# A macaron block with a state-space scan: half of each state's output scaled on ScalarE and added by an accumulating DMA, and the value projection in float32

**Profile.** How to read it: one execution, slowest core, us unless ns; L and a number is a source line. 1 busy time by engine, 2 the same in 40 slices (tenths; PEclk the granted TensorE clock), 3 DMA queues, 4 the chain that set the end, 5 groups by cost and what they waited for, 6 DMA issues and landing times. The chain is left out here.

```text
span 4708.3 us, 62495 instructions
## 1 busy us (share of the span) xinstructions
PE 4042.5 (86%) x17664; PEld 2490.8 (53%) x17664; DVE 4483.4 (95%) x5729; ACT 2977.6 (63%) x4899; POOL 3513.1 (75%) x2188
## 2 busy tenths in 40 slices
PE   5788988988988888988888888988988888988966
PEld 3455555555555555555555555555555555555544
DVE  1899999999999999999999999999999999999995
ACT  3566766656766666766666666666766666766653
POOL 2777787777887787777777777777877777877773
PEclk8799999999999999999999999999999999999978
DMA  1011111111110111110111110111110111110110
GB/s 67 27 41 46 50 50 37 41 50 46 50 50 28 51 50 46 50 51 28 50 46 49 51 46 32 50 46 51 50 46 32 50 46 50 50 46 32 41 41 23
DMA packets 73416, 210.50 MB, mean 45 GB/s; under 512 B 6273, under 2 KB 6529, under 8 KB 72642
## 3 DMA queue, kind: packets, MB, share of 16 engines
q1 hardware_dynamic: 73026, 205.98, 12.5%
HBM read 171.35 MB, written 34.60 MB: 44 GB/s over the span
## 5 line engine op out<-in xcount | busy, mean ns | idle before, releaser
L468 POOL TENSOR_TENSOR dbx<-u,b_all 128x2048 f32<-128x2048 f32 x512 | 2333.4, 4557 | 1.4 <-issue 1.2
L505 ACT ACTIVATE dec<-dt,neg_a 128x512 f32<-128x512 f32 x2048 | 1417.0, 692 | 1407.8 <-DVE h L636 1362.7
L636 DVE TENSOR_TENSOR_SCAN h<-dec,state,dbx 128x512 f32<-128x512 f32 x1536 | 1951.2, 1270 | 25.3 <-POOL state L452 11.1
L737 PEld LDWEIGHTS h_tok<-eye,h 128*128 128x128 f32 x8192 | 1011.6, 144 | 1452.5 <-issue 1147.4
L737 PE MATMUL h_tok<-eye,h 128*128 128x128 f32 x8192 | 1292.9, 282 | 504.3 <-DVE h L636 416.2
L652 DVE SCALAR_TENSOR_TENSOR xs<-h_tok,bc_tok,xs 128x512 f32<-128x512 f32 x2048 | 1484.1, 725 | 27.1 <-PE h_tok L737 24.1
L787 PE MATMUL ring<-mixed,w_k 128*128 128x512 f32 x2048 | 1016.2, 611 | 41.3 <-DVE mixed L686 41.3
L787 PE MATMUL ring<-w_r,mixed 128*128 128x512 f32 x2048 | 996.3, 595 | 0.0
L636 DVE TENSOR_TENSOR_SCAN h<-dec,dbx 128x512 f32<-128x512 f32 x512 | 618.4, 1208 | 14.4 <-ACT dec L505 12.7
L426 POOL TENSOR_TENSOR xs<-xs,gated 128x512 f32<-128x512 f32 x256 | 327.3, 1284 | 331.6 <-DVE gated L700 328.4
L787 PEld LDWEIGHTS ring<-mixed,w_k 128*128 128x128 f32 x2048 | 354.0, 197 | 268.3 <-issue 251.5
(11 more groups left out here) (54 smaller groups left out, 3010.8 us busy)
## 6 DMA issues: line engine op xcount, KB each, us to landing
b_all<-scratch_b SPq DMA_DIRECT2D x256, 512.0 KB, 3.6
xs<-in_x SPq DMA_DIRECT2D x32, 1024.0 KB, 5.5
out_y<-xs SPq DMA_DIRECT2D x32, 1024.0 KB, 5.2
w_k<-in_wk_t SPq DMA_DIRECT2D x1, 1024.0 KB
w_r<-in_wr_t SPq DMA_DIRECT2D x1, 1024.0 KB
h<-in_wv_t SPq DMA_DIRECT2D x1, 1024.0 KB
scratch_b<-bc_t SPq DMA_DIRECT2D x64, 16.0 KB
w_x<-in_xp_t SPq DMA_DIRECT2D x1, 192.0 KB
```

Of the source, the lines that this page charges most:

```text
L468: pool.tensor_tensor(dbx[:, n % 2], u[:], b_n, ALU.mult).then_inc(dbx_ready, 1)
L505: act.activation(dec[:, unit % 2], dt[:, j % 2, g], ACT.Exp, scale=neg_a[:, g, n:n + 1]).then_inc(dec_ready, 1)
L636: dve.tensor_tensor_scan(h[:, n % 2, g], dec[:, unit % 2], dbx[:, n % 2, g], 0.0 if j % PER_BATCH == 0 else state[:, n, g:g + 1], ALU.mult ...
L737: ins = pe.transpose(h_tok[:, unit % 2, g * P:(g + 1) * P], h[:, m % 2, g, t * P:(t + 1) * P], eye[:])
```

**Timings so far.**

| what | value |
|---|---|
| time, median of 3 runs | 4709.05 us (4706.69 to 4709.15) |
| span of the profiled execution (the page gives no other time of it) | 4708.3 us |
| VectorE (DVE) busy | 4483.4 us, 95% |
| TensorE (PE) busy | 4042.5 us, 86% |
| GpSimd (POOL) busy | 3513.1 us, 75% |
| ScalarE (ACT) busy | 2977.6 us, 63% |
| granted TensorE clock, mean | 0.964 |

**Task.**

```python
x = x + 0.5 * ffn(layernorm(x))
x = x + ssm(layernorm(x))
x = x + 0.5 * ffn(layernorm(x))

def ffn(x):                       # x_prev: x one token earlier
    r = sigmoid((mu_r * x + (1 - mu_r) * x_prev) @ W_r.T)
    k = (mu_k * x + (1 - mu_k) * x_prev) @ W_k.T
    return r * (square(relu(k)) @ W_v.T)

def ssm(x):
    dt_r, B, C = split(x @ x_proj_w.T + x_proj_b)           # 64 + 16 + 16
    dt = softplus(dt_r @ dt_proj_w.T + dt_proj_b)
    A = -exp(A_log)                                         # 512 x 16
    # for each of the 16 states n: h = exp(dt * A[:, n]) * h + dt * x * B[:, n]
    return sum_n(h_n * C[:, n])
```

**Change tried.** In each state, token tiles 0 and 2 stay with VectorE. Tiles 1 and 3 are multiplied by C on ScalarE into a buffer `weighted` (four states deep), and GpSimd issues one DMA of 512 KB for each state that adds them to `xs`; it issues a DMA only after the one before has landed. The value projection becomes one float32 product, and the rounding on ScalarE and the subtraction on GpSimd go. The last stage of the timetable's K1 moves to the start of the next round. Core of the diff:

```diff
-ORDER = (some("K1", 0, 3) + some("R1", 0, 0, 1, 2, 3)
+ORDER = (some("K1", 0, 0, 1, 2, 3) + some("R1", 0, 0, 1, 2, 3)
...
-         + some("T1", -1, 2) + some("V2", 2, 2) + some("T1", -1, 3) + some("V2", 2, 3)
-         + some("K1", -1, 0, 1, 2))
+         + some("T1", -1, 2) + some("V2", 2, 2) + some("T1", -1, 3) + some("V2", 2, 3))
...
-PE_STEPS = {"T": 1, "Z": 1, "K": DG, "R": DG, "V": 3 * DG, "P": DG, "C": 1, "D": 1}
-ACT_STEPS = {"T": 2, "Z": 1, "K": 3, "R": 1, "V": 0, "P": 2, "C": 1, "D": 2}
+PE_STEPS = {"T": 1, "Z": 1, "K": DG, "R": DG, "V": DG, "P": DG, "C": 1, "D": 1}
+ACT_STEPS = {"T": 2, "Z": 1, "K": 2, "R": 1, "V": 0, "P": 2, "C": 1, "D": 2}
...
+SCALE_LATER = 4
+HALF = TT // 2
+PARTS = 4
+ADD_LATER = 3
...
+        weighted = sb("weighted", [P, PARTS, HALF, D])
...
-            def split_key(it, j, which, k):
-                pool.wait_ge(rounded, count(it, rounded, DG * ffn_number(KIND[which], j) + k + 1))
-                pool.tensor_tensor(key_low[:, k].bitcast(F32R), relu[:, k], key_high[:, k], ALU.subtract).then_inc(
-                    key_split, 1)
...
+            def await_weighted(it, j, n):
+                if n == 0:
+                    pool.wait_ge(normed[2], count(it, normed[2], TT * (j + 1)))
+                pool.wait_ge(scaled, count(it, scaled, HALF * (N * j + n + 1)))
+                if (at := count(it, landed, 16 * (N * j + n))) is not None:
+                    pool.wait_ge(landed, at)
+
+            def add_weighted(j, n):
+                pool.dma_start(xs[:, j % RING, 1::2], weighted[:, n % PARTS], accum_op=ALU.add).then_inc(landed, 16)
...
+            def save_state(it, j, n):
+                pool.wait_ge(scanned, count(it, scanned, DG * (N * j + n + 1)))
                 pool.tensor_tensor(state[:, n, :], h[:, n % 2, :, T - 1], ones[:], ALU.mult).then_inc(saved, 1)
...
+            def earlier(it, slot, back):
+                j, n = (it.i - 1, slot - back) if slot >= back else (it.i - 2, slot - back + N)
+                return (j, n) if 0 <= j < chunks else None
             def body(it):
                 for slot in range(N):
+                    weighed = earlier(it, slot, ADD_LATER)
+                    kept = earlier(it, slot, 2) if it.has(1) else None
+                    if weighed:
+                        await_weighted(it, *weighed)
+                    if kept:
+                        save_state(it, *kept)
+                    if weighed:
+                        add_weighted(*weighed)
                     if it.has(1):
                         drive(it, it.i - 1, slot)
...
+            def scale_column(it, j, unit):
+                m, t = unit // TT, unit % TT
+                if m == 0 and t == 1:
+                    act.wait_ge(*read_through(it, j, "C", 0))
+                if t == 1 and (at := count(it, landed, 16 * (N * j + m - PARTS + 1))) is not None:
+                    act.wait_ge(landed, at)
+                act.wait_ge(h_turned, count(it, h_turned, N * TT * j + unit + 1))
+                act.activation(weighted[:, m % PARTS, t // 2], h_tok[:, unit % 2], ACT.Copy,
+                               scale=bc_tok[:, j % 2, t, N + m:N + m + 1]).then_inc(scaled, 1)
...
-                elif what == "K" and step == 2:
-                    act.wait_ge(squared, count(it, squared, DG * ffn_number(KIND[piece[1]], j) + k + 1))
-                    act.copy(key_high[:, k].bitcast(F32R), relu[:, k]).then_inc(rounded, 1)
...
+                    if phase >= SCALE_LATER and (phase - SCALE_LATER) % 2 and it.has(1):
+                        scale_column(it, it.i - 1, phase - SCALE_LATER)
...
-                    if phase >= SUM_LATER and it.has(1):
+                    if phase >= SUM_LATER and (phase - SUM_LATER) % 2 == 0 and it.has(1):
                         sum_column(it, it.i - 1, phase - SUM_LATER)
...
                 if step == 0 and kind == 1:
-                    dve.wait_ge(summed, count(it, summed, N * TT * (j + 1)))
+                    dve.wait_ge(summed, count(it, summed, N * HALF * (j + 1)))
+                    dve.wait_ge(landed, count(it, landed, 16 * N * (j + 1)))
...
-                if (at := count(it, summed, N * TT * j + unit - 1)) is not None:
-                    pe.wait_ge(summed, at)
+                if (at := count(it, scaled if t % 2 else summed, HALF * (N * j + m) + t // 2)) is not None:
+                    pe.wait_ge(scaled if t % 2 else summed, at)
...
-                    return ((key_low if part == 1 else key_high)[:, c, cols].bitcast(F32R),
-                            (w_v_low if part == 2 else w_v_high)[:, c].bitcast(F32R))
+                    return key[:, c, cols], w_v[:, c]
```

More of the change, by code:

```diff
@@ L22 @@
 F32 = mybir.dt.float32
-F32R = mybir.dt.float32r
 ALU = mybir.AluOpType
@@ L60 @@
          + some("T1", -1, 0) + some("V2", 2, 0) + some("T1", -1, 1) + some("V2", 2, 1)
-         + some("T1", -1, 2) + some("V2", 2, 2) + some("T1", -1, 3) + some("V2", 2, 3)
-         + some("K1", -1, 0, 1, 2))
-PE_COST = {"T": 0.8, "Z": 0.5, "C": 0.3, "V": 0.25}
-PE_STEPS = {"T": 1, "Z": 1, "K": DG, "R": DG, "V": 3 * DG, "P": DG, "C": 1, "D": 1}
-ACT_STEPS = {"T": 2, "Z": 1, "K": 3, "R": 1, "V": 0, "P": 2, "C": 1, "D": 2}
+         + some("T1", -1, 2) + some("V2", 2, 2) + some("T1", -1, 3) + some("V2", 2, 3))
+PE_COST = {"T": 0.8, "Z": 0.5, "C": 0.3}
+PE_STEPS = {"T": 1, "Z": 1, "K": DG, "R": DG, "V": DG, "P": DG, "C": 1, "D": 1}
+ACT_STEPS = {"T": 2, "Z": 1, "K": 2, "R": 1, "V": 0, "P": 2, "C": 1, "D": 2}
 LATER = dict(T=0, Z=1, K=1, R=1, V=0, P=1, C=0, D=0, mix=1)
 LOGARITHMS = 4
-STATS_SLOT = 9
+STATS_SLOT = 10
 KIND = {"1": 0, "2": 1, "Z": 2}
@@ L84, in timetable @@
     pool = [[] for _ in range(N)]
-    begun_at, filled_at, read_at, split_at, normed_at = {}, {}, {}, {}, {}
+    begun_at, filled_at, read_at, normed_at = {}, {}, {}, {}
     steps = [(lag, p, k, s) for p, k, lag in ORDER for s in range(PE_STEPS[p[0]])]
@@ L116, in timetable @@
             give_pool(at, "dt", 0)
-        if p[0] == "K":
-            split_at[p, k] = give_pool(at, "K" + p[1], k)
     for p, k in in_turn:
@@ L125, in timetable @@
             read_at[p, k] = give_pool(at, "A" + p[1], k)
-    for kind, at in (("2", 2 * PHASES + SUM_LATER), ("Z", read_at["V1", TT - 1] + 1), ("1", -PHASES + 4 * STATS_SLOT)):
+    for kind, at in (("2", 2 * PHASES + 4 * ADD_LATER - 4), ("Z", read_at["V1", TT - 1] + 1), ("1", -PHASES + 4 * STATS_SLOT)):
         for s in range(TT + 1):
@@ L134, in timetable, with check_order @@
         normed_at[kind] = at
-    check_order(begun_at, filled_at, read_at, split_at, normed_at)
+    check_order(begun_at, filled_at, read_at, normed_at)
     return pe, act, dve, pool
-def check_order(begun_at, filled_at, read_at, split_at, normed_at):
+def check_order(begun_at, filled_at, read_at, normed_at):
     for piece in ("T1", "T2", "Z"):
@@ L148, in check_order @@
         assert begun_at["K" + which, 0] > max(read_at["T" + which, g] for g in range(DG)), ("K", which)
-        assert begun_at["V" + which, 0] > max(split_at["K" + which, g] for g in range(DG)), ("V", which)
+        assert begun_at["V" + which, 0] > max(read_at["K" + which, g] for g in range(DG)), ("V", which)
     assert begun_at["P", 0] > max(read_at["Z", g] for g in range(DG))
@@ L208, in macaron_kernel @@
         w_k = sb("w_k", [P, DG, D])
-        w_v_high = sb("w_v_high", [P, DG, D])
-        w_v_low = sb("w_v_low", [P, DG, D])
+        w_v = sb("w_v", [P, DG, D])
         w_x = sb("w_x", [P, DG, PROJ])
@@ L228, in macaron_kernel @@
         carry = sb("carry", [P, 2, 2, DG])
-        relu = sb("relu", [P, DG, T])
-        key_high = sb("key_high", [P, DG, T])
-        key_low = sb("key_low", [P, DG, T])
+        key = sb("key", [P, DG, T])
+        positive = sb("positive", [P, DG, T])
         gate = sb("gate", [P, TT, D])
@@ L242, in macaron_kernel @@
         h = sb("h", [P, 2, DG, T])
-        w_v_raw = h[:, 0]
         state = sb("state", [P, N, DG])
@@ L256, in macaron_kernel @@
         consts = sem("consts")
-        v_scaled = sem("v_scaled")
-        v_high = sem("v_high")
         a_exp = sem("a_exp")
@@ L272, in macaron_kernel @@
         squared = sem("squared", 2 * DG)
-        rounded = sem("rounded", 2 * DG)
-        key_split = sem("key_split", 2 * DG)
         x_added = sem("x_added", 2 * TT)
@@ L284, in macaron_kernel @@
         h_turned = sem("h_turned", N * TT)
-        summed = sem("summed", N * TT)
+        summed = sem("summed", N * HALF)
+        scaled = sem("scaled", N * HALF)
+        landed = sem("landed", 16 * N)
         def count(it, semaphore, value):
@@ L340, in _ @@
             for dst, src in ((eye[:], ident), (mu[:, 0], mu_r), (mu[:, 1], mu_k), (b_x[:], xp_b),
-                             (neg_a[:], a_log), (w_k[:], wk_t), (w_r[:], wr_t), (w_v_raw, wv_t), (w_x[:], xp_t),
+                             (neg_a[:], a_log), (w_k[:], wk_t), (w_r[:], wr_t), (w_v[:], wv_t), (w_x[:], xp_t),
```

(53 more changed lines are left out.)

**Outcome.** New time over old: 1.0113, so slower.

The changed kernel takes 4761.49 us (4760.66 to 4763.95) against 4709.1 us (4706.69 to 4710.64): a ratio of 1.0113, 95% interval 1.0098 to 1.0127. It is slower by 1.1%, clear of the noise but within 2%; the forecast was 4350 us.

A forecast was written before the change was run, and what follows sets the result against it. TensorE was taken as the longest engine: 4042 + 30 = some 4070 us, plus 280 us of waits among three engines locked by pairs of buffers, giving 4350 us, between 4190 and 4620 us, with a 0.80 chance of faster.

The forecast's parts named there:

- VectorE set the pace before: In the kernel before, VectorE was said to set the pace, busy 4483.4 of 4708.3 us.
- 665 were forecast: VectorE's additions: taking away half of 2048 saves 742 us at most, counted as about 665, leaving some 3820 us.
- VectorE would wait for GpSimd: In slots also holding step sizes or feed-forward additions, the DMA issue before the driving term makes VectorE wait; no separate size.
- 280 us of waits: Allowance for waits among three engines near 3800 to 4100 us, locked by pairs of buffers, added to TensorE's 4070.
- TensorE's 4070: TensorE as longest engine after the change: 4042 us plus 30 for the float32 value projection, some 4070 us.
- VectorE's 95%: In the kernel before, VectorE alone ran at 95%; the prediction set its allowance for waits beside this.
- priced at 30 us of TensorE: Value projection on TensorE: 1016 us as float32 against 987 us for three float32r parts, so about 30 us more.
- guessed at 1.5 us of GpSimd for each state: GpSimd's 512 DMA issues at a guess of 1.5 us each, bringing its work from 3190 to 3950 us.
- The rival: Accumulating DMAs, each landing before the next issue: at 9.5 us each, 512 set 4860 us; chance of slower 0.16.

**Why the prediction was wrong.**

The forecast was 4350 us and faster; measured were 4761 us and slower by 1.1%.

Cut a chunk into 16 slots, one for each state: from the first scan of a state on VectorE to the first scan of the next. The last slot, up to the next chunk's first scan, is called the turn.

The main cause of the outcome: at the turn the scan waits for a serial run of GpSimd work (the step sizes `dt` 4.97 us, one addition of a feed-forward output 1.27, the driving terms' first factor `u` 4.94, the DMA issue 1.14, the driving term `dbx` 4.90). The turn takes 16.7 us where it took 7.4, which is an estimated 32 x 9.3 = 298 us; the other 15 slots of a chunk gained only 7.5 us together, 240 us. With the step sizes and u cut to 8 of 512 columns, and nothing else changed, the turn took 9.3 us and the kernel 4579 us: 182 us less, and faster than before by 2.7%. That turns the outcome round, but it is less than half of the 411 us by which the forecast missed.

- Right: VectorE set the pace before, and its work fell by 600 us (665 were forecast). Also right in kind: the prediction said that VectorE would wait for GpSimd where a slot also holds the step sizes. But it set no price on it.
- The step that failed: "I allow 280 us of waits over TensorE's 4070 and arrive at 4350 us". The allowance was set beside VectorE's 95% before, when that one engine was full in every slot. After, TensorE is busy 4169 us and idle 590. In one chunk from the middle of the run it idles 5.6 us in the turn and 9.2 us in the other 15 slots, so 32 x 14.8 = 474 us, and the rest at the two ends. The 5.6 us stand where the scan waits for GpSimd, for which the sum had no term; in the kernel before GpSimd was already full in the last two slots of a chunk (7.90 of 7.90 and 7.40 of 7.40 us), so these could not shrink with VectorE's work. The 9.2 us come from alternation: in each ordinary slot either TensorE or VectorE is full or nearly so. The larger of the two, slot by slot, sums to 125.2 of 126.1 us, though TensorE alone has only 116.9 and VectorE 112.6. The sum of one engine is a lower bound that this kernel does not come near. That the buffers of two states keep the slots from evening out is argued; no run had deeper ones.
- The float32 value projection was priced at 30 us of TensorE from the busy times of its groups; TensorE's busy time rose by 127 us. The busy time of a group of short matmuls holds their tails, which overlap with the next instruction. In the kernel before (timeline: start, us, operation, count), four float32r matmuls make room for the next instruction after 1.01 us, four halves of float32 ones after 1.72:

```profile
1657.36 1.18 PE L787 MATMUL ring<-w_v_high,key_high 128*128 128x512 f32 x4
1658.37 0.60 PE L737 MATMUL h_tok<-eye,h 128*128 128x128 f32 x4
...
1671.86 1.88 PE L787 MATMUL ring<-mixed,w_k 128*128 128x512 f32 x4
1673.58 0.60 PE L737 MATMUL h_tok<-eye,h 128*128 128x128 f32 x4
```

  So one step of the product is 3 x 0.25 = 0.76 us in float32r and 0.86 in float32, some 105 us over 1024 steps. The Trainium skill, "Trainium Kernel Development and Optimization", section Performance Expectations, says of matmul busy time that it "is a bad metric for how close a kernel is to roofline, because matmuls are pipelined"; these rows agree as to the pipelining (1.18 us recorded, the next start after 1.01), and show that it misprices two forms against each other too. It did not decide the result: with three float32r products again in the whole change the kernel took 4752 us, 0.2% less, while in the kernel before, with VectorE doing all sums and the timetable's order kept, the float32 product cost 3.2% (4857 us).
- The DMA issue was guessed at 1.5 us of GpSimd for each state, and that was near: the issue is recorded with 1.23 us, its record overlaps with that of the driving term behind it, and the two together take 5.8 us where the driving term alone takes 4.5, so 1.3 us more, in two cases of three with a gap of some 0.26 us ahead. Without any DMA and the waits for it the kernel took 4665 us, 96 us less, and the turn still 15.6 us. So the DMAs are a second cost and not the cause of the turn.
- The rival, that each accumulation must land before the next is issued and so sets the time, was wrong: it lands in 5.0 us, and with a quarter of the bytes it landed in 3.1 us and the kernel took 4733 us, 0.6% less.
- Why the chain was hidden before: the logarithms, from which the step sizes are made, stood six of a chunk's 64 phases earlier, and VectorE's own work of 12.5 + 7.9 + 7.4 us in the last three slots covered GpSimd's chain. Their later place lengthens the turn even where VectorE has its old work: with all sums back on VectorE and no DMA it was 14.4 us in the new order and 7.4 in the order of before. But the place alone does not win the time: those two kernels took 4838 and 4857 us. With the logarithms five phases earlier in the whole change the kernel took 4743 us: the turn shrank to 12.0 us, the slot two before it grew from 8.0 to 11.8, and GpSimd was full through the last two.

What stays open: the work cut from the turn (182 us), the DMAs (96 us) and float32r with the short turn (another 41 us: 4538 instead of 4579) come to 319 of the 411 us, and only the last was measured together with another; the rest is not accounted for. Also open are why the float32 product costs 3% where VectorE is full, and whether a timetable that spreads step sizes and u over many slots would free the 182 us; no run tried either.

**What to carry to other kernels.**

Before work is taken off the busiest engine, cut the steady state into its slots and write beside each the busy time of every engine: the sum over slots of the largest is a closer estimate than the largest of the sums. In this case the rule was read off the finished trace and not tried as a forecast. Put to the 16 slots of one chunk before, with two additions of 0.725 us taken off VectorE in each, the larger of TensorE and VectorE comes to some 130 us, where TensorE's sum alone gives 125 and 142.8 were measured: closer, and still too low. Look for the serial chain that the busy engine has been covering at the turn of a loop; here some 16 us of GpSimd work (step sizes, one addition, u, driving term) had cost nothing as long as it started early enough behind work that VectorE had to do anyway. Price two forms of a matmul by the start of the next instruction, not by the busy time of their groups.

**What the runs showed of the hardware.**

- An accumulating DMA of 512 KB within the core's SBUF landed in 5.0 us, one of 128 KB in the same number of rows in 3.1 us. The Trainium skill, "DMA: Bandwidth & Descriptors", section Anatomy of one DMA — SWDGE (gpsimd) path, fits 2.0 us plus bytes over 436 GB/s, an estimate of 3.2 and 2.3 us by that page; these runs show more, and a smaller share of it fixed: a line through their two points, as an estimate, has some 2.5 us at no bytes, half of the 5.0, where the page's 2.0 is over 60% of 3.2.
- Issuing it took GpSimd 1.23 us with 512 KB and 1.24 us with 128 KB (mean of 512 each), so the time went with the number of rows or the issue itself, not with the bytes. The driving term that follows is recorded with 5.01 us, and with 4.54 without the DMAs; but its record starts before that of the issue ends (in one case 0.77 us after the start of an issue of 1.14 us). From the start of the issue to the end of the driving term it takes 5.8 us, against 4.5 for the driving term alone, so the two together cost what the issue itself does, and the driving term is not slower.
- With three float32r products in the whole change, TensorE's mean granted clock fell from 0.962 to 0.947. In one chunk the turn ran at 0.80, so partly at the lower level of 1.2 GHz; TensorE had been busy 7.28 of the 10.2 us before it. In the whole change with the float32 product the turn of one chunk ran at 1.00, after 8.21 busy of 9.9 us.
